# Two feed-forward stages: a third gate bank, and output products three blocks behind

**Profile.** How to read it: one execution, slowest core, us unless ns; L and a number is a source line. 1 busy time by engine, 2 the same in 40 slices (tenths; PEclk the granted TensorE clock), 3 DMA queues, 4 the chain that set the end, 5 groups by cost and what they waited for, 6 DMA issues and landing times.

```text
span 2994.2 us, 71035 instructions
## 1 busy us (share of the span) xinstructions
PE 2471.1 (83%) x22569; PEld 1829.3 (61%) x22569; DVE 2233.5 (75%) x5869; ACT 1632.6 (55%) x4985; POOL 1510.3 (50%) x1916
## 2 busy tenths in 40 slices
PE   3788888897888878988889887898888888888977
PEld 1467565575656756667556665567665676655756
DVE  7787777867687776877768767787777877778776
ACT  3673447735476254853548535574456834477353
POOL 2683337723486234852358524584336833377233
PEclk6899999999999989999899999999989999999999
DMA  7100100010000100001000010000100001000010
GB/s 252 38 5 11 44 5 13 5 29 27 17 2 5 33 23 16 2 9 29 23 16 5 5 35 18 16 5 5 45 7 16 5 9 47 5 13 5 23 33 8
DMA packets 60842, 68.08 MB, mean 23 GB/s; under 512 B 6505, under 2 KB 53226, under 8 KB 60043
## 3 DMA queue, kind: packets, MB, share of 16 engines
q1 hardware_dynamic: 60430, 63.07, 6.8%
HBM read 46.20 MB, written 16.85 MB: 21 GB/s over the span
## 4 chain that ended last, share of the span: by engine, by line
PE 33%; issue 22%; DVE 21%; POOL 13%; ACT 6%; DVEq 1%; POOLq 1%; ACTq 0%
PE banks L721 7%; PE banks L723 7%; PE banks L722 7%; POOL arena L1239 5%; POOL farena L1293 4%; PE banks L776 2%; PE banks L957 2%; POOL arena L1255 2%; DVE small L1443 2%; ACT arena L1120 1%; DVE mcols L1449 1%; DVE xs L1327 1%; DVE arena L1337 1%; ACT arena L1103 1%; DVE hf L1326 1%
## 5 line engine op out<-in xcount | busy, mean ns | idle before, releaser
L1293 POOL TENSOR_TENSOR farena<-farena 128x256 f16<-128x256 f32 x352 | 237.6, 677 | 553.2 <-ACT farena L1186 553.2
L1284 POOL TENSOR_TENSOR arena<-arena 128x1024 f16<-128x1024 f32 x128 | 272.5, 2129 | 401.2 <-ACT arena L1136 401.2
L1239 POOL TENSOR_SCALAR arena<-arena,small 128x128 f32<-128x128 f32 (+1 forms) x512 | 394.7, 784 | 101.4 <-DVE small L1377 101.4
L721 PE MATMUL banks<-hth,whi 128*128 128x256 f16 x1536 | 426.9, 278 | 3.3 <-DVE farena L1417 3.3
L722 PE MATMUL banks<-htl,whi 128*128 128x256 f16 x1536 | 427.5, 278 | 0.0
L723 PE MATMUL banks<-hth,wlo 128*128 128x256 f16 x1536 | 427.4, 278 | 0.0
L1177 ACT ACTIVATE farena<-banks 128x256 f32<-128x256 f32 x352 | 134.5, 382 | 419.3 <-PE banks L723 353.4
L1129 ACT ACTIVATE arena<-banks 128x1536 f32<-128x1536 f32 x128 | 185.6, 1450 | 271.9 <-PE banks L965 270.0
L1255 POOL TENSOR_TENSOR arena<-arena 128x384 f32<-128x384 f32 x258 | 259.2, 1005 | 46.7 <-DVE arena L1350 46.6
L1120 ACT ACTIVATE arena<-arena,small 128x128 f32<-128x128 f32 (+1 forms) x512 | 277.0, 554 | 0.0
L1415 DVE SCALAR_TENSOR_TENSOR farena<-farena,banks 128x256 f32<-128x256 f32 x352 | 146.6, 417 | 137.6 <-ACT farena L1177 134.2
(11 more groups left out here) (223 smaller groups left out, 8121.5 us busy)
## 6 DMA issues: line engine op xcount, KB each, us to landing
arena<-in_wall_dram SPq DMA_DIRECT2D x16, 730.0 KB, 6.7
gate<-gates_dram SPq DMA_DIRECT2D x32, 256.0 KB, 3.4
stacks<-vl SPq DMA_DIRECT2D x48, 128.0 KB, 2.4
qst<-stacks SPq DMA_DIRECT2D x128, 48.0 KB
kst<-stacks SPq DMA_DIRECT2D x128, 48.0 KB
xin<-in_x_dram SPq DMA_DIRECT2D x18, 256.0 KB, 2.7
stacks<-q1h SPq DMA_DIRECT2D x32, 128.0 KB, 2.4
out_dram<-xs SPq DMA_DIRECT2D x16, 256.0 KB, 2.2
```

The costliest lines, as they stand in the source:

```text
L721: nc.tensor.matmul(dst, lhs[0], rhs[0], start=start, stop=False, skip_group_check=skip)
L1239: nc.gpsimd.tensor_scalar(a, a, ri0[:, y, 2 * t + k:2 * t + k + 1], None, ALU.mult).then_inc(p_norm.handle, 1)
L1284: nc.gpsimd.tensor_tensor(p1l[:, y, 0:1024], p1[:, y, 0:1024], p1h[:, y, 0:1024], ALU.subtract).then_inc(lo_pool.handle, 1)
L1293: nc.gpsimd.tensor_tensor(fl[:, z, :], fa[:, z, :], fh[:, z, :], ALU.subtract)\
```

**Timings so far.**

- time, median of 3 runs: 2994.98 us (2993.55 to 3007.11)
- profiled execution: 2996.06 us, span 2994.2 us
- TensorE busy: 2471.1 us (83%)
- VectorE busy: 2233.5 us (75%)
- ScalarE busy: 1632.6 us (55%)
- GpSimd busy: 1510.3 us (50%)
- TensorE in a stretch of ff0 (1338.40 to 1399.50): 58.62 of 61.10 us
- VectorE in it: 43.26 us
- TensorE in a stretch of ff1 (1498.50 to 1538.50): 36.67 of 40.00 us
- VectorE in it: 26.44 us

**Reference program.**

```python
# layer 0: eight routed experts of 176 and a shared one of 352, side by side: 1760 hidden columns
out = jax.nn.silu(x @ gw) * (x @ uw) @ dw          # per expert
acc + ce[:, None] * out                            # ce: the token's combine weight of that expert
shared = silu(x @ s_gate_w + s_gate_b) * (x @ s_up_w + s_up_b) @ s_down_w + s_down_b
...
# layer 1: 1024 hidden columns
hidden = silu(einsum('bsd,hd->bsh', x, W1)) * einsum('bsd,hd->bsh', x, W3)
out = einsum('bsh,dh->bsd', fwht(hidden), W2)      # the transform is folded into W2 at the start
```

**Patch.** Gates go through banks 0, 1 and 5 in turn; output products stand three blocks behind; the combine weights of a block are spread after the gates of the next block, and VectorE multiplies by them ahead of the next block's products. The halves have four buffers and tanh one, so tanh of a block waits for the first product of the block before. Residuals and norms in `ORDER` are moved to suit.

```diff
@@ order of the work
 AFTER_FF0 = {2: [("lnb", 1, 1)], 3: [("lnc", 1, 1), ("lnd", 1, 1)], 6: [("rt", 1)], 7: [("rt2", 1)],
-             8: [("rt3", 1)], 10: [("ct", 1)], 15: [("resf", 0, 0), ("lna", 2, 0)], 16: [("lnb", 2, 0)],
+             8: [("rt3", 1)], 10: [("ct", 1)], 16: [("resf", 0, 0), ("lna", 2, 0)], 17: [("lnb", 2, 0)],
              18: [("lnc", 2, 0), ("lnd", 2, 0)], 20: [("q1", 0)], 21: [("k1", 0)], 24: [("v1", 0)],
-             28: [("at1", 0)], 29: [("resf", 0, 1), ("lna", 2, 1)]}
+             29: [("at1", 0)], 30: [("resf", 0, 1), ("lna", 2, 1)]}
...
-             7: [("mc", 0), ("lna", 0, 0)], 8: [("lnb", 0, 0)], 9: [("resf", 1, 0)],
-             10: [("lnc", 0, 0), ("lnd", 0, 0)], 17: [("resf", 1, 1)]}
+             7: [("mc", 0), ("lna", 0, 0)], 8: [("lnb", 0, 0)],
+             9: [("lnc", 0, 0), ("lnd", 0, 0)], 10: [("resf", 1, 0)], 18: [("resf", 1, 1)]}
...
-for _v in range(2, 2 * J0 + 2):
+for _v in range(2, 2 * J0 + 3):
...
-for _v in range(2, 2 * J1 + 2):
+for _v in range(2, 2 * J1 + 3):
@@ buffers
-        th, fa, fh, fl = carve(farena, [(2 * T, F32), (3 * T, F32), (3 * T // 2, F16), (3 * T // 2, F16)])
+        th, fa, fh, fl = carve(farena, [(T, F32), (3 * T, F32), (2 * T, F16), (2 * T, F16)])
...
+        gu_bank = (0, 1, 5)
@@ TensorE
+                def gate_up(f, v):
...
+                    if v >= 3:
+                        wait(gu_read, n - 3)
+                    elif f:
+                        wait(*((a_exp, W1G) if v == 2 else (a_max, 2 * W1G)))
+                    else:
+                        wait(*((pt_lo, 2 * U0) if v == 2 else (rope_mul, 2 * U0)))
+                    bk = bank[gu_bank[v % 3]]
...
+                def weigh(v):
+                    s, j = divmod(v, J0)
+                    if j == 0:
+                        wait(misc_free, MISC[("ct", s)])
+                    if v < 2:
+                        wait(s_max, 4 * U0)
+                    else:
+                        wait(ce_read, v - 1)
+                    nc.tensor.matmul(bank[3 + v % 2][:, 0:T], rows_[:, j * P:(j + 1) * P], ctt[:, s, :],
+                                     start=True, stop=True).then_inc(ce_mm.handle, 1)
+
+                def down(f, v):
...
+                    wait(hid_lo, n)
...
                 def ff(f, v):
...
+                    J = ff_dims(f)[0]
...
+                        gate_up(f, v)
+                    if not f and 1 <= v <= 2 * J:
+                        weigh(v - 1)
+                    if v >= 3:
+                        down(f, v - 3)
@@ ScalarE
                             wait(gu_mm, n)
-                            nc.scalar.activation(th[:, (n - 1) % 2, :], bank[(n - 1) % 2][:, 0:T], ACT.Tanh,
+                            wait(gu_half, n - 1)
+                            nc.scalar.activation(th, bank[gu_bank[v % 3]][:, 0:T], ACT.Tanh,
                                                  scale=0.5 / WS).then_inc(gu_tanh.handle, 1)
@@ VectorE
+                def weighed(v):
...
+                    wait(gu_read, n)
+                    wait(ce_mm, v + 1)
+                    nc.vector.tensor_tensor(fa[:, z, :], fa[:, z, :], bank[3 + v % 2][:, 0:T], ALU.mult)\
+                        .then_inc(ce_read.handle, 1)
+
+                def products(f, v):
...
                     wait(gu_tanh, n)
...
+                    wait(hid_lo, n - 3)
+                    nc.vector.scalar_tensor_tensor(out=fa[:, z, :], in0=th, scalar=1.0, in1=bk[:, 0:T],
+                                                   op0=ALU.add, op1=ALU.mult).then_inc(gu_half.handle, 1)
+                    wait(gu_half, n)
                     nc.vector.scalar_tensor_tensor(out=fa[:, z, :], in0=fa[:, z, :],
...
+                def ff(f, v):
+                    J = ff_dims(f)[0]
+                    if not f and 1 <= v <= 2 * J:
+                        weighed(v - 1)
+                    if v < 2 * J:
+                        products(f, v)
```

More of the change, by code:

```diff
@@ L239, in build @@
         encl = encl.rearrange("p (t k n) -> p t k n", t=TT, k=2)
-        th, fa, fh, fl = carve(farena, [(2 * T, F32), (3 * T, F32), (3 * T // 2, F16), (3 * T // 2, F16)])
-        th = th.rearrange("p (k n) -> p k n", k=2)
+        th, fa, fh, fl = carve(farena, [(T, F32), (3 * T, F32), (2 * T, F16), (2 * T, F16)])
         fa = fa.rearrange("p (k n) -> p k n", k=3)
-        fh = fh.rearrange("p (k n) -> p k n", k=3)
-        fl = fl.rearrange("p (k n) -> p k n", k=3)
+        fh = fh.rearrange("p (k n) -> p k n", k=4)
+        fl = fl.rearrange("p (k n) -> p k n", k=4)
         p1, p1h, p1l = carve(arena, [(2 * 1536, F32), (2 * 768, F16), (2 * 768, F16)])
@@ L548, in build @@
         gu_tanh = signal("gu_tanh", NGU)
+        gu_half = signal("gu_half", NGU)
         gu_read = signal("gu_read", NGU)
@@ L843, in at0 @@
                         encode(u - 3)
+                def gate_up(f, v):
+                    J, wg, wu, _ = ff_dims(f)
+                    s, j = divmod(v, J)
+                    n = n_gu(f, v)
+                    if j == 0:
+                        wait(h_lo, n_ln(3 if f else 1, s))
+                    if v >= 3:
[5 more added lines that the diff above has]
+                    bk = bank[gu_bank[v % 3]]
+                    bias = not f and j >= JB
+                    for k, name in enumerate((wg, wu)):
+                        for c in range(DC):
+                            last = mm3(bk[:, k * T:(k + 1) * T],
+                                       w_of(name, c * J * P + j * P, P), h_of(s, c), c == 0,
+                                       c == DC - 1 and not bias)
+                        if bias:
+                            a = (BG, BU)[k] + (j - JB) * P
+                            last = nc.tensor.matmul(bk[:, k * T:(k + 1) * T], rows_[:, a:a + P], ones_[:, :],
+                                                    start=False, stop=True)
+                    last.then_inc(gu_mm.handle, 1)
@@ new lines, in down @@
+                def down(f, v):
+                    J, _, _, wd = ff_dims(f)
+                    stage_ = 3 if f else 1
+                    s, j = divmod(v, J)
+                    n = n_gu(f, v)
+                    wait(hid_lo, n)
+                    ob = bank[o_bank[(stage_, s)]]
+                    if j == 0:
+                        if s == 0:
+                            wait(*((a_exp, W1G) if f else (enc_lo, U0)))
+                        else:
+                            wait(*((pv_read, W1G // 2) if f else (o_read, n_o(0, 1))))
+                    z = (n - 1) % 4
+                    for t in range(TT):
+                        last = mm3(ob[:, t * D:(t + 1) * D],
+                                   (fh[:, z, t * P:(t + 1) * P], fl[:, z, t * P:(t + 1) * P]),
+                                   w_of(wd, j * D, D), j == 0 and t == 0, f == 1 and j == J - 1, skip=True)
+                        if not f and j == J - 1:
+                            last = nc.tensor.matmul(ob[:, t * D:(t + 1) * D], ones_[:, 0:P], rows_[:, BD:BD + D],
+                                                    start=False, stop=True, skip_group_check=True)
+                    if j == J - 1:
+                        last.then_inc(o_mm.handle, 1)
@@ L845, in ff @@
                 def ff(f, v):
-                    J, wg, wu, wd = ff_dims(f)
-                    stage_ = 3 if f else 1
+                    J = ff_dims(f)[0]
                     if v < 2 * J:
[L849 to L902, removed]
@@ L1180, in stage @@
                             n = n_gu(f, v - 1)
-                            z = (n - 1) % 3
+                            z = (n - 1) % 4
                             if f:
@@ L1185, in stage @@
                                 wait(ce_read, v)
-                            nc.scalar.activation(fh[:, z, :], fa[:, z, :], ACT.Copy).then_inc(hid_hi.handle, 1)
+                            nc.scalar.activation(fh[:, z, :], fa[:, (n - 1) % 3, :], ACT.Copy).then_inc(hid_hi.handle, 1)
                     elif kind == "at1":
@@ L1290, in stage @@
                             n = n_gu(f, v - 1)
-                            z = (n - 1) % 3
+                            z = (n - 1) % 4
                             wait(hid_hi, n)
-                            nc.gpsimd.tensor_tensor(fl[:, z, :], fa[:, z, :], fh[:, z, :], ALU.subtract)\
+                            nc.gpsimd.tensor_tensor(fl[:, z, :], fa[:, (n - 1) % 3, :], fh[:, z, :], ALU.subtract)\
                                 .then_inc(hid_lo.handle, 1)
@@ L1405, in at0 @@
                                                 ALU.subtract).then_inc(enc_lo.handle, 1)
[L1407 to L1410, removed]
+                def weighed(v):
+                    n = n_gu(0, v)
+                    z = (n - 1) % 3
+                    wait(gu_read, n)
[3 more added lines that the diff above has]
+                def products(f, v):
                     n = n_gu(f, v)
-                    z, bk = (n - 1) % 3, bank[(n - 1) % 2]
```

(7 more changed lines are left out.)

**Predicted.** TensorE was taken as the bound in both feed-forward stages. Per pass 0.4 + 0.2 + 0.75 - 0.2 - 0.4 - 0.1 = 0.65 us, about 5 us in eight, gave 2989 us, range 2966 to 3003.

**After the run.** The kernel now needs 0.71% less time.

The changed kernel takes 2977.15 us, median of 6 runs (2962.69 to 2981.90), against 2996.57 us for the kernel before in the same comparison. The ratio is 0.9929, 95% interval 0.9909 to 0.9949: 0.7% faster, 19.4 us where about 5 us were forecast. The profiled execution took 2980.27 us, with a span of 2978.5 us.

A forecast was written before the change was run, and what follows sets the result against it.

The forecast's parts named there:

- Waits for the halves go, waits for the norms come: TensorE's 55.0 us in 48 waits for GpSimd's low halves go, but most have a second wait right behind.
- The size of what comes back: Block 17, first feed-forward stage: TensorE's 1.82 us wait for halves replaced by an estimated 1.8 us wait for xn.
- The rest of the first feed-forward stage: Per pass: gate wait gains 0.4 us; 0.2 us lost at the start, 0.4 us at the end.
- 0.2 lost at the start: Start of the first feed-forward stage: a norm follows the wait, so nothing gained and 0.2 us lost per pass.
- 0.4 lost at the end: End of the first feed-forward stage: three blocks drain, with the weights later, losing 0.4 us per pass.
- a last 0.1: A final 0.1 us per pass subtracted in the sum, with no place or reason given.
- The gate bank: TensorE's 3.3 us of waits for a gate bank go with a third bank, gaining 0.4 us per pass.
- The second feed-forward stage: Gains about 0.2 us per pass at a middle wait and 0.75 us at its end; nothing at the 1.27 us wait.
- 0.2 at a wait in its middle: Second feed-forward stage: about 0.2 us per pass gained from a middle wait.
- 0.75 at its end: Second feed-forward stage's end: the 0.87 us wait before the next pass's first projections goes, gaining 0.75 us per pass.
- The way to slower that was named: One tanh buffer makes ScalarE and VectorE alternate; each pass loses 2 us more at its norms, 3010 us; slower 0.10.

**Why the gain was four times the forecast.**

**The main cause.** The change makes the kernel 0.7% faster because the output products stand three blocks behind and the combine weights come one block later, both together. With three blocks behind but the weights back at their own block the kernel took 3008.38 us, ratio 1.0048 (1.0025 to 1.0071); with the later weights but two blocks behind it took 2999.62, ratio 1.0013 (0.9999 to 1.0027); with both 2977.15, ratio 0.9929. The depth takes away TensorE's waits for the low halves (55.0 us before, none with the weights put back, 73.9 with the depth put back). The norms are where TensorE stands next, and the later weights bring them sooner: the wait at the norm in the middle of the first feed-forward stage is 2.04 us with the weights put back and 1.12 in the change. Of these 0.92 us, 0.52 come from the residual, which begins sooner because its block's weight product no longer stands ahead of it, and 0.35 from xn, the normalised rows, which VectorE writes in 1.08 us instead of 1.43. The longer waits also brought the lower clock: with the weights put back the stage took 78.07 us in the one of eight passes that kept the upper clock and 81.2 to 81.4 us in the other seven, against 76.60 in the change. The gain does not need the third gate bank: with two banks the changed kernel took 2967.07 us. The moved residuals and the single tanh buffer were not tried by themselves.

**Waits for the halves go, waits for the norms come: right.** The prediction said that most of TensorE's 55 us of waits for the low halves would come back as waits for xn, which the norm's transposes read. They did: 55.0 us for the halves and 3.3 for a gate bank became 2.3 for the halves and 36.8 for xn. With the norm transposes moved one block later the kernel took 2955.35 us, so those waits did hold time back, though a higher clock in the attention of layer 1 (6.0 us less there) is part of that.

**The size of what comes back: the step that failed.** The prediction put an estimated 1.8 us at the residual's norm in the middle of the first feed-forward stage, no less than the 1.82 us that went; 1.12 us were measured. Two parts of the estimate account for the difference. The prediction had TensorE arrive at that norm's transposes at about 1373.2 us of the trace before, with that wait gone; but the transposes start at 1375.38 there, which less 1.82 is 1373.56, so by its own 1375.0 for the end of xn the wait was 1.4 us. And it did not count that xn itself gets shorter: 1.44 us before, 1.08 in the change, which leaves about 1.1 us, as measured. With the weights later, one of GpSimd's subtractions runs beside xn instead of two; with the weights put back alone, xn was again 1.43 us and the wait 2.04 us. The prediction moves xn by 1.6 us where a block takes TensorE about 2.1, so whether it counted the residual's earlier place can't be told from it.

**The rest of the first feed-forward stage.** In all the prediction had this stage 0.3 us a pass slower: 0.4 gained at the gate bank, 0.2 lost at the start, 0.4 lost at the end, and a last 0.1 in its sum for which it gives no reason. The stage is 2.22 us a pass faster, 17.7 us in eight passes: more than the whole miss. Counted from start to start of the matmuls around each wait, the 2.22 us of one pass are 0.57 for the gate bank, 0.70 for the wait in the middle, 0.74 for three short waits for the low halves, 0.08 at the start and 0.13 at the end. The three short waits showed only 0.04 to 0.13 us of idle time each, so the 55.0 us do not hold them and the sum put them at nothing. At the start a 1.55 us wait for xn stands in place of a 1.47 us wait for the halves, so nothing was lost. At the end the 0.76 us wait for the halves became 0.29, while the wait behind it, for the residual, grew from 1.99 to 2.35: nothing was lost there either.

**The gate bank.** Forecast 0.4 us a pass, from the 3.3 us of waits. With two banks in the changed kernel the first feed-forward stage took 77.08 us a pass instead of 76.60, so 0.48: right for the stage. It did not show in the whole time, which was 10 us lower with two banks (2967.07), at a higher clock in the attention of layer 1.

**The second feed-forward stage.** Forecast a gain of 0.95 us a pass (0.2 at a wait in its middle and 0.75 at its end, where the next pass's first projections start). With the start of the next pass, which follows it, it is 0.46 us a pass shorter (55.36 to 54.90, means of seven): right in sign, half in size. The wait ahead of the next pass's first transposes fell from 2.58 to 2.00 us, but the wait of the next transposes behind it grew from 1.02 to 2.38 (means of the same seven).

**The clock in the attention of layer 1: not in the forecast.** Four of eight passes had the lower mean clock there, against one before, and the stage took 5.7 us more in all; a second trace of the change showed five of eight long passes. One run of the change had a mean clock of 0.945 and took 2962.69 us; runs of the kernel before at 0.945 took 2994.39 to 2997.32. So at an equal clock the change is worth some 32 us or a little more, and about 13 of them (32 less the 19.4 measured) go back as a rule. Why that stage's clock falls more often is open: the instructions in it are the same, and no run took it apart. With two gate banks only one pass of eight had the lower mean, and that is open too.

**The way to slower that was named: it did not come.** One buffer for the tanh was to make ScalarE and VectorE take turns, at a cost of 2 us a pass at the norms. No wait of TensorE for a gate bank is left in the changed kernel, and in the middle of the first feed-forward stage xn ended 4.92 us after the residual began, against 5.28 before. What the single buffer costs by itself no run shows.

**What to carry to other kernels.**

When one wait is taken away, look at which wait of the same engine follows, and follow the chain that feeds it with the durations and the order that the change gives, not with those of before. A deeper pipeline on one engine can move its waits to the next producer instead of taking them away; here each half alone gained nothing, and both together 0.7%. And count a wait by the distance from start to start: a short wait in a stream of overlapping matmuls may show hardly any idle time and still cost its restart, as three did here, 0.74 us a pass.

**What the runs showed of the hardware.**

**VectorE slowed by GpSimd.** The pair of instructions that writes xn took 0.73 us where GpSimd did nothing beside it (all 16 such pairs in each trace of before and after took 0.7). In the middle of the first feed-forward stage it took 1.08 us in the change, beside one of GpSimd's subtractions, and 1.44 before the change and 1.43 with the weights put back alone, beside two. Wherever such a subtraction had started first, the xn instruction beside it ended 0.15 us after the subtraction did (128 cases in these three traces, without exception). In the changed kernel, with the pair alone at the start of the attention of layer 1:

```profile
322.45 0.73 DVE L1575 TENSOR_SCALAR xn<-xs,small 128x256 f32<-128x256 f32 x2
```

The Trainium skill, "SBUF — State Buffer", section "SBUF: two separate sides", says that VectorE and GpSimd share one pair of ports as an exclusive lock: a GpSimd instruction, or a VectorE instruction in a two-port mode or with two SBUF inputs, holds it for the whole instruction if it starts first, and the other waits. The three durations here agree, about 0.35 us for each subtraction beside the pair, and so do the 0.15 us. So moving GpSimd's work against VectorE's changes VectorE's own times: in the change one subtraction instead of two stands beside xn in the middle of the stage.

**The clock fell behind waits of two microseconds and more in a busy stage.** Inside the first feed-forward stage waits of 1.1 to 1.8 us left the granted clock at 1.00 in every pass, before and after the change. With the weights put back alone the waits there were 2.4 and 2.0 us, and the clock fell from its upper level (2.4 GHz) to the lower (1.2 GHz) right behind them in seven of eight passes, at a cost of about 3.2 us a pass (81.2 against 78.07 with the same waits). That is about 22 of the 31 us by which that kernel is slower than the change. With the norm transposes one block later as well there was one wait of 2.39 us, and the clock fell behind it in all eight passes. The 2.0 us wait always stood behind a 2.4 us one, so no run shows what it does alone.
